# Moving the layernorms' constant and two feed-forward scales from GpSimd to VectorE

**Profiler page.** How to read it: one execution, slowest core, us unless ns; L and a number is a source line. 1 busy time by engine, 2 the same in 40 slices (tenths; PEclk the granted TensorE clock), 3 DMA queues, 4 the chain that set the end, 5 groups by cost and what they waited for, 6 DMA issues and landing times.

```text
span 105.2 us, 1863 instructions; the slowest of 8 cores (103.6 to 105.2 us)
## 1 busy us (share of the span) xinstructions
PE 69.6 (66%) x486; PEld 38.7 (37%) x486; DVE 78.3 (74%) x156; ACT 54.1 (51%) x96; POOL 58.7 (56%) x87
## 2 busy tenths in 40 slices
PE   3929976999796995940498924850399047579740
PEld 1308744353374733310134402410234027457320
DVE  0303426886899989824889879996999995899961
ACT  0792669964796999269856222235034026224110
POOL 6403100000095989997799899355873995996000
PEclk9999998555555579997559999587559985557995
DMA  1999999999990000000000000000000000000002
GB/s 28 183 235 281 305 327 364 321 308 288 295 380 19 0 0 3 0 0 0 0 0 0 9 0 0 0 0 0 0 0 0 0 0 0 0 9 0 3 0 100
DMA packets 2604, 9.10 MB, mean 86 GB/s; under 512 B 417, under 2 KB 1314, under 8 KB 1954
## 3 DMA queue, kind: packets, MB, share of 16 engines
q1 hardware_dynamic: 2160, 8.78, 27.2%
q10 hardware_dynamic: 434, 0.20, 0.7%
HBM read 8.72 MB, written 0.26 MB: 85 GB/s over the span
## 4 chain that ended last, share of the span: by engine, by line
DVE 24%; PE 23%; issue 20%; POOL 13%; ACT 10%; DMA 6%; DVEq 1%; SPq 1%; POOLq 1%; ACTq 0%
DMA ctxT<-in_ctxT 6%; PE bank L490 3%; DVE b_hq L1156 3%; PE bank L520 3%; PE bank L679 3%; DVE late L1212 3%; POOL w L317 3%; PE bank L551 3%; DVE late L1176 2%; DVE q L1091 2%; PE bank L527 2%; DVE soft L1055 2%; ACT raw L835 2%; PE bank L464 2%; PE bank L556 2%
## 5 line engine op out<-in xcount | busy, mean ns | idle before, releaser
L457 PE MATMUL bank<-zeros 128*128 128x512 bf16 x70 | 22.2, 465 | 1.8 <-POOL eps L269 1.8
L457 PEld LDWEIGHTS bank<-zeros 128*128 128x128 bf16 x70 | 7.9, 117 | 11.4 <-issue 8.0
L297 POOL TENSOR_TENSOR x_all<-x_all,tail 128x256 f32<-128x256 f32 x2 | 1.7, 831 | 18.3 <-DMA tail<-in_w_tail 18.3
L311 POOL TENSOR_TENSOR raw<-raw,q 128x512 f32<-128x512 f32 x8 | 11.1, 1402 | 1.3 <-DVE q L1096 1.3
L317 POOL TENSOR_TENSOR w<-raw,q 128x512 bf16<-128x512 f32 x8 | 9.9, 1255 | 0.0
L679 PE MATMUL bank<-d_xT,w 128*128 128x128 fp8e4 x64 | 6.9, 298 | 1.5 <-ACT d_xT L894 1.5
L1055 DVE TENSOR_TENSOR soft<-soft 128x512 f16<-128x512 f32 x8 | 6.7, 855 | 1.0 <-ACT soft L815 1.0
L679 PEld LDWEIGHTS bank<-d_xT,w 128*128 128x128 bf16 x64 | 6.4, 140 | 2.1 <-issue 2.0
L835 ACT ACTIVATE raw<-raw,winv 128x1024 f32<-128x1024 f32 x6 | 6.7, 1148 | 0.7 <-DVE winv L1078 0.7
L815 ACT ACTIVATE soft<-bank,pad_col 128x512 f32<-128x512 f32 x8 | 5.2, 682 | 2.7 <-PE bank L556 2.7
L996 DVE BATCH_NORM_STATS2 a_st<-x_all 128x6 f32<-128x256 f32 x2 | 0.9, 426 | 7.5 <-DMA x_all<-in_x 7.5
(11 more groups left out here) (161 smaller groups left out, 186.9 us busy)
## 6 DMA issues: line engine op xcount, KB each, us to landing
raw<-in_w_gating SPq DMA_DIRECT2D x1, 2048.0 KB, 21.4
raw<-in_w_gate SPq DMA_DIRECT2D x1, 1024.0 KB, 10.7
raw<-in_w_up SPq DMA_DIRECT2D x1, 1024.0 KB, 12.9
raw<-in_w_down SPq DMA_DIRECT2D x1, 1024.0 KB, 15.6
raw<-in_w_linear SPq DMA_DIRECT2D x1, 1024.0 KB, 23.9
lnw<-in_ln_w SPq DMA_DIRECT2D x1, 512.0 KB, 24.5
tail<-in_w_tail SPq DMA_DIRECT2D x1, 386.0 KB, 22.2
cb<-in_consts_b SPq DMA_DIRECT2D x1, 384.0 KB, 8.0
```

The costliest lines, as they stand in the source:

```text
L311: G.tensor_tensor(raw8[:, w, part], raw8[:, w, part], magic[w][:, part], ALU.add).then_inc(E["w_add"], 1)
L457: mm(bank[at][:], zeros[:, 0:P], zeros[:], start=True, stop=True)
```

**Timings so far.**

| | before |
|---|---|
| median of 3 runs | 106.72 us (106.57 to 107.21) |
| profiled execution | 106.78 us, its span on the slowest core 105.2 us |
| VectorE busy | 78.3 us (74%), 156 instructions |
| TensorE matmuls busy | 69.6 us (66%) |
| GpSimd busy | 58.7 us (56%), 87 instructions |
| ScalarE busy | 54.1 us (51%) |
| chain that ended last, by engine | VectorE 24%, TensorE 23%, issue 20%, GpSimd 13%, ScalarE 10%, DMA 6% |
| VectorE busy in 62 to 92 us | 26.77 of 30.00 us |

**Reference program.**

```python
def _layernorm(x, axis=-1, eps=1e-05):
    m = jnp.mean(x, axis=axis, keepdims=True)
    v = jnp.var(x, axis=axis, keepdims=True)
    return (x - m) / jnp.sqrt(v + eps)
...
    # first feed-forward; bit_linear quantizes x to 8 bits per row and w to -1, 0, 1
    h = jax.nn.silu(bit_linear(x, w_gate)) * bit_linear(x, w_up)
    h = rms_norm(h, ln_weight)       # weight * h * rsqrt(mean(h * h) + 1e-6)
    return bit_linear(h, w_down)
...
x = x + _L0_xattn_ref(_layernorm(x), ctx_2048, ctx_2048, mask, ...)
x = x + _L0_ffn_ref(_layernorm(x), ...)
x = x + _L1_xattn_ref(32, 64, 256, w, u, _layernorm(x), ctx_2048)
x = x + _L1_ffn_ref(_layernorm(x), ...)
```

**Modification.** The eight `variance` steps (two tiles in each of four layernorms) leave GpSimd and go to VectorE, each right behind `mean_and_variance`; the constant is now an immediate, and the tile `eps` goes. `b_scales` and `b_rms_scale` also go to VectorE, right behind `b_integers` of the same tile. The functions keep their semaphores.

```diff
--- before.py
+++ after.py
@@ -107,7 +107,6 @@
         zeros = sb("zeros", [P, 512], BF16)
         half = sb("half", [P, TILES])
         unread = sb("unread", [P, 4])
-        eps = sb("eps", [P, TILES])
         ones = sb("ones", [P, P])
         pad_col = sb("pad_col", [P, TILES])
 
@@ -265,8 +264,7 @@
             G = nc.gpsimd
 
             G.memset(zeros[:], 0.0)
-            G.memset(half[:], -0.5)
-            G.memset(eps[:], LN_EPS).then_inc(E["p_set"], 1)
+            G.memset(half[:], -0.5).then_inc(E["p_set"], 1)
             G.memset(k3[:, :, :, PARTS - 1, :], 0.0)
             G.memset(q3[:, :, :, PARTS - 1, :], 0.0).then_inc(E["p_set"], 1)
             G.memset(vbd[:], 0.0).then_inc(E["p_set"], 1)
@@ -281,10 +279,6 @@
             last.then_inc(E["p_set"], 1)
             pool.wait_ge(E["p_set"], 5)
 
-            def variance(t, s):
-                pool.wait_ge(E[f"{s}_aggr"], t + 1)
-                G.tensor_tensor(ln_ve[s][:, t:t + 1], ln_mv[s][:, t, 1:2], eps[:, 0:1], ALU.add).then_inc(E[f"{s}_ve"], 1)
-
             def root(t, s):
 
                 pool.wait_ge(E[f"{s}_ve"], t + 1)
@@ -316,16 +310,6 @@
                 part = slice(h * 512, (h + 1) * 512)
                 G.tensor_tensor(w8[:, w, part], raw8[:, w, part], magic[w][:, part], ALU.subtract).then_inc(E["w_8"], 1)
 
-            def b_scales(t):
-                pool.wait_ge(E["b_dq"], t + 1)
-                pool.wait_ge(E["w_scale"], 2)
-                G.tensor_tensor(bs[:, t, 4:6], bs[:, t, 1:2].broadcast_to([P, 2]), wsq[:, 0:2], ALU.mult).then_inc(E["b_cu"], 1)
-
-            def b_rms_scale(t):
-
-                pool.wait_ge(E["b_cu"], t + 1)
-                G.tensor_scalar(bs[:, t, 17:18], bs[:, t, 5:6], bs[:, t, 5:6], 1.0 / HID, ALU.mult, ALU.mult).then_inc(E["b_c2"], 1)
-
             def b_weigh(t):
 
                 pool.wait_ge(E["ld_lnw"], 16)
@@ -378,8 +362,6 @@
                 pool.wait_ge(E["c_Ev"], t + 1)
                 G.tensor_tensor(c_t1[:, t, 0, :, :], c_t1[:, t, 0, :, :], c_Ev[:, t, :, :], ALU.add).then_inc(E["c_v2"], 1)
 
-            variance(0, "a")
-            variance(1, "a")
             root(0, "a")
             root(1, "a")
             a_bias(0)
@@ -387,22 +369,16 @@
             a_bias(1)
             w_put_on(0, 0)
             w_put_on(0, 1)
-            variance(0, "b")
             root(0, "b")
             w_put_on(0, 2)
             w_put_on(0, 3)
             w_take_off(0, 0)
             w_take_off(0, 1)
             w_take_off(0, 2)
-            b_scales(0)
-            variance(1, "b")
             root(1, "b")
             w_take_off(0, 3)
-            b_scales(1)
-            b_rms_scale(0)
             b_weigh(0)
             b_mean_square(0, 0)
-            b_rms_scale(1)
             b_mean_square(0, 1)
             b_rms(0)
             w_put_on(1, 0)
@@ -415,7 +391,6 @@
             b_rms(1)
             w_put_on(1, 3)
             b_down_scale(1)
-            variance(0, "c")
             root(0, "c")
             w_take_off(1, 0)
             w_take_off(1, 1)
@@ -423,20 +398,17 @@
             c_key_exponent(0)
             w_put_on(2, 0)
             c_value_in(0)
-            variance(1, "c")
             root(1, "c")
             c_value_now(0)
             c_values(0)
             w_take_off(1, 3)
             c_key_exponent(1)
             c_value_in(1)
-            variance(0, "d")
             root(0, "d")
             c_value_now(1)
             c_values(1)
             w_put_on(2, 1)
             w_put_on(2, 2)
-            variance(1, "d")
             root(1, "d")
             w_put_on(2, 3)
             w_take_off(2, 0)
@@ -999,6 +971,10 @@
                 dve.wait_ge(E[f"{s}_bn"], t + 1)
                 V.bn_aggr(ln_mv[s][:, t, :], ln_st[s][:, t, :]).then_inc(E[f"{s}_aggr"], 1)
 
+            def variance(t, s):
+                dve.wait_ge(E[f"{s}_aggr"], t + 1)
+                V.tensor_scalar(ln_ve[s][:, t:t + 1], ln_mv[s][:, t, 1:2], LN_EPS, None, ALU.add).then_inc(E[f"{s}_ve"], 1)
+
             def normalise(t, s, dst):
                 dve.wait_ge(E[f"{s}_rstd"], t + 1)
                 V.tensor_scalar(dst[:, t, :], x_all[:, t, :], ln_mv[s][:, t, 0:1], ln_rs[s][:, t:t + 1],
@@ -1108,6 +1084,15 @@
                 dve.wait_ge(E["b_am"], t + 1)
                 V.tensor_scalar(bs[:, t, 1:2], bs[:, t, 0:1], ln_rs["b"][:, t:t + 1], QUANT_EPS, ALU.mult, ALU.max).then_inc(E["b_dq"], 1)
 
+            def b_scales(t):
+                dve.wait_ge(E["w_scale"], 2)
+                dve.wait_ge(E["b_dq"], t + 1)
+                V.tensor_scalar(bs[:, t, 4:6], wsq[:, 0:2], bs[:, t, 1:2], None, ALU.mult).then_inc(E["b_cu"], 1)
+
+            def b_rms_scale(t):
+                dve.wait_ge(E["b_cu"], t + 1)
+                V.tensor_scalar(bs[:, t, 17:18], bs[:, t, 5:6], bs[:, t, 5:6], 1.0 / HID, ALU.mult, ALU.mult).then_inc(E["b_c2"], 1)
+
             def b_inverse_scale(t):
                 dve.wait_ge(E["b_dq"], t + 1)
                 V.reciprocal(bs[:, t, 2:3], bs[:, t, 1:2]).then_inc(E["b_rc"], 1)
@@ -1255,9 +1240,11 @@
 
             statistics(0, "a", "ld_x0")
             mean_and_variance(0, "a")
+            variance(0, "a")
             a_centre(0)
             statistics(1, "a", "ld_x1")
             mean_and_variance(1, "a")
+            variance(1, "a")
             a_centre(1)
             a_keys_low(0)
             a_keys_low(1)
@@ -1293,6 +1280,7 @@
             a_sum(0)
             statistics(0, "b", "a_x1")
             mean_and_variance(0, "b")
+            variance(0, "b")
             a_inverse_sums(1)
             b_centre(0)
             a_normalise_heads(1)
@@ -1302,10 +1290,13 @@
             w_powers(1)
             b_factor(0)
             b_integers(0)
+            b_scales(0)
+            b_rms_scale(0)
             a_sum(1)
             statistics(1, "b", "a_x1")
             w_constants(1)
             mean_and_variance(1, "b")
+            variance(1, "b")
             b_centre(1)
             b_largest_of_x(1)
             b_scale(1)
@@ -1314,6 +1305,8 @@
             b_factor(1)
             b_gated(0, 1)
             b_integers(1)
+            b_scales(1)
+            b_rms_scale(1)
             b_weigh(0)
             b_largest(0)
             b_hidden_scale(0)
@@ -1330,6 +1323,7 @@
             statistics(0, "c", "b_x2")
             b_hidden_inverse(1)
             mean_and_variance(0, "c")
+            variance(0, "c")
             b_hidden_factor(1)
             b_hidden_integers(1, 0)
             normalise(0, "c", c_x)
@@ -1344,6 +1338,7 @@
             statistics(1, "c", "b_x2")
             c_state(0, 1)
             mean_and_variance(1, "c")
+            variance(1, "c")
             c_weights(0)
             c_state(0, 0)
             c_all_weights(0)
@@ -1358,6 +1353,7 @@
             statistics(0, "d", "c_x3")
             c_state(1, 1)
             mean_and_variance(0, "d")
+            variance(0, "d")
             c_weights(1)
             c_state(1, 0)
             c_all_weights(1)
@@ -1367,6 +1363,7 @@
             c_sum(1)
             statistics(1, "d", "c_x3")
             mean_and_variance(1, "d")
+            variance(1, "d")
             d_gated(0, 0)
             d_gated(0, 1)
             normalise(1, "d", d_x)
```

**After the run.** Faster: a run takes 0.9% less time than it did.

The change makes the kernel faster: 105.91 us median (105.46 to 106.76, 20 runs) against 106.94 us before (106.51 to 107.65, 20 runs). The ratio is 0.991, with a 95% interval of 0.989 to 0.994, so 0.6 to 1.1% less.

The account below looks back on a forecast made before the run. The prediction took the kernel, where the change acts first, as bound by order on GpSimd. Its terms, -1.6 us and +0.2 us, gave -1.4 us and so 105.3 us, range 104.3 to 106.6.

Parts of the forecast that it names:

- The mechanism: First feed-forward: the first SiLU's scales wait on GpSimd behind three take-offs, idling ScalarE 3.09 us; moving them ends this.
- The SiLU's start: First feed-forward: the SiLU's table load on ScalarE starts near 43.5 us in place of 45.77.
- The bound behind it, tile 1's root: First feed-forward: the root, still behind GpSimd's take-offs, binds next, 0.45 us earlier; gated products 1.2 and 2.0 us earlier.
- Tile 1's scales: First feed-forward: two scale instructions in VectorE's queue cost 0.5 to 0.6 us; hidden scale 1.5 to 1.8 us earlier.
- The later layernorms: Layernorms after the first feed-forward: each variance addition costs VectorE 0.2 to 0.3 us; 0 to 0.4 us loss in all.
- The sum: Whole kernel: -1.6 us and +0.2 us, so -1.4 us, giving 105.3 us.
- the likeliest case: Whole kernel: 105.3 us, faster by over 1%, chance 0.66; within 1% had 0.27.
- the forecast path: First feed-forward, SiLU's scales through gated products to the hidden scale, which comes 1.5 to 1.8 us earlier.
- The other side: VectorE's queue sets the end, about 12 times 0.3 us, TensorE's clock falls: 108.0 us; slower by over 1%: 0.07.

**Why the prediction was right in direction and too large by a third.**

**The mechanism: right.** The prediction said that the first SiLU's scales sit on GpSimd behind three take-offs of weight rounding, that ScalarE idles 3.09 us for them, and that this wait would go. It went to 0.98 us, ended by the gate matmul. That this is the main cause of the measured gain is shown by moving that one scale alone: 105.54 us, ratio 0.989 (0.984 to 0.994), against 0.991 (0.989 to 0.994) for the whole change, while the eight variance additions alone gave 1.000 (0.997 to 1.003).

**The SiLU's start: mis-sized.** The prediction kept the gate matmuls at their old time and let the table load start near 43.5 us, 2.3 us earlier than at 45.77. Counted from the first statistics of the first feed-forward, it started 1.07 us earlier (8.01 in place of 9.08). The integers of tile 0, which feed those matmuls, themselves came 1.04 us later (5.22 in place of 4.18). With the variances alone on VectorE they are at 5.22 too, with the scales alone at 4.18, so it is the addition ahead of them. It costs 0.29 us directly, and with it the bit test on weight exponents, an instruction of 128 x 2048, took 2.19 us in place of 1.44. On two cores after the change it took 1.30, and there the integers came at 4.47, later by the 0.29 alone. Before, the integers had over 2 us to spare, which is why the variances alone cost nothing there; once the scale was early they led the path.

**The bound behind it, tile 1's root: the step that failed.** The prediction took the root as bound by GpSimd's take-offs and 0.45 us earlier. It became bound by VectorE: GpSimd idled 1.23 us for VectorE's addition, and what uses the root started 0.29 us later (10.31 in place of 10.02). The prediction had charged nothing for the two scale instructions of tile 0, which stand ahead of tile 1's statistics and took 1.12 and 0.21 us there. With the four scale instructions alone moved, those statistics started 1.41 us later (6.95 in place of 5.54); with the additions as well, 2.45 later (7.99). The first gated product thus gained 0.43 us and not 1.2, the second 1.06 and not 2.0; the second now waits for ScalarE, which rounds a weight between the two SiLUs.

The 1.12 us of the scale deserve a look of their own, since a twin took 0.23. In this stretch GpSimd runs weight instructions of 128 x 512 back to back, and the two engines take turns. On core 1 the bit test started at 37.94, just behind a GpSimd instruction of 37.89 to 39.05, and ended at 40.13; GpSimd's next one, from 39.00, then took 2.14 us in place of 1.2; the integers ended at 41.30, 0.16 behind it, and the scale at 42.34, 0.04 behind the take-off of 41.10 to 42.30. Made as two of one column the scale took 0.20 us each, inside one GpSimd take-off (42.06 to 43.26 us on core 0 of that kernel). The Trainium skill, SBUF — State Buffer, section "Who interferes with whom", says that such an instruction in a mode that uses both ports takes the port pair that it shares with GpSimd, and that whichever engine starts second is fully blocked until the first has finished. By that page a `tensor_scalar` can be blocked in this way, and the trace agrees: 1.12 us against 0.23. The Trainium skill, VectorE: DVE Perf Modes, section "Mode 2×_2P — use both read ports for one tensor", asks for an outermost dimension that is not one and is even, or odd and the same in source and destination; the pair has an even one. That a single column escapes is shown here by the 0.20 us. The runs show the hold and its dependence on width; that the shared ports are its reason is the page's account.

**Tile 1's scales: right.** Forecast at 0.5 to 0.6 us in VectorE's queue, they took 0.51 (on core 1 the first starts at 48.11 us, what follows both at 48.62). The integers ahead of them took 0.66 us in place of 0.34, and together this ate 0.83 of the 1.06 us: the row maximum starts 0.23 us earlier. The hidden scale then gains 0.28 more, as it no longer waits for GpSimd (0.46 us before), and starts 0.51 us earlier, where 1.5 to 1.8 had been forecast.

**The later layernorms: the size right, the way wrong.** The prediction put each addition at 0.2 to 0.3 us where it stands in VectorE's queue, and up to 0.4 us of loss in all. In the recurrent block the stretch from the second statistics to the second exponent scan takes 6.26 us in place of 5.94. It does so in all three kernels with the additions on VectorE and in none of those without (5.94 and 5.93). But the addition's own time was gone two instructions later (0.02 us left); what became longer is one sum of 128 x 256, 0.88 us in place of 0.39. It now starts inside a GpSimd product, which without the addition ahead of it begins 0.52 us earlier behind the mean and variance. So the loss came from what the faster GpSimd ran into and not from the addition's own time. In the last layernorm the shorter hop gives 0.08 back: from its second statistics to the last sum 13.93 us in place of 14.01. In all, from the first statistics of the recurrent block to the last sum, the median of the cores is unchanged (42.53 before, 42.54 after), but the cores lie further apart: 42.36 to 42.70 before, 41.96 to 43.71 after. The core that ended last was the one at 43.71.

**The sum.** -1.4 us was forecast for the likeliest case, and -1.03 measured between the medians (-0.9 by the ratio). The time, 105.91 us, lies in the range of 104.3 to 106.6, but the likeliest case, faster by over 1%, did not come: the interval of 0.6 to 1.1% lies mostly within 1%. That the miss is no larger is in part luck: on the forecast path only 0.51 us of 1.5 to 1.8 came, and 0.32 more came behind it, in a stretch for which the prediction had nothing. The other side, in which twelve longer steps on VectorE outweigh the early SiLU, did not come either: the eight additions alone were no slower than before. Nor was TensorE's clock lower. Averaged over the spans of all cores, a mix of its two levels, it was granted 0.777 of 2.4 GHz after the change and 0.761 in the kernel before (the runs beside the experiments). From 90 to 96 us of the profiled executions, in the last feed-forward, it was 0.50 to 0.75 of 2.4 GHz before, and after 0.72 to 1.00 on seven cores and 0.50 on core 7. The higher clock isn't what made the kernel faster either: the additions alone had 0.774 and no gain, the four scales alone 0.762 and the gain of the whole change.

What stays open: from the hidden scale to the first statistics of the recurrent block the gain grows by another 0.32 us (medians of the cores, 23.02 against 23.85). There the two products of hidden integers took 1.77 us in place of 2.28 on six of the cores and 2.87 on cores 4 and 7, which points to the same blocking in another order, but no run isolated it. Open too is why the cores drift apart in the recurrent block: from its second statistics to the first of the last layernorm it takes 9.49 to 10.72 us in the three kernels with the additions on VectorE, and 9.85 to 9.87 on all cores of the three without. On core 1 after the change (10.72) VectorE waited 0.59 us for a matmul there, and a `tensor_scalar` of 128 x 256 then took 0.82 us in place of 0.28.

**What to carry to other kernels.**

Read a cross-engine wait by what stands ahead of the producer in its queue, not by the producer's own length: here an instruction of 0.19 us held ScalarE for 3.09, and moving it alone gave all that moving twelve gave. Then walk the path again with the wait gone: the next bound was the receiving engine's own queue, and every small thing put ahead of it there, free before, was paid in full. Where GpSimd streams wide tensors, price a VectorE instruction of one input by what GpSimd is doing at that moment, or make it one column wide. An engine that gets faster changes what its next instructions collide with: look at those too. Where the slowest core sets the time, look at each core: a median over cores can gain what the slowest one loses.

**What the runs showed of the hardware that had not been expected.**

- A `tensor_scalar` of 128 x 2 took 1.12 us while GpSimd ran 128 x 512 two-input instructions back to back, and 0.23 us when it fell between them. The same work as two of 128 x 1 took 0.20 us each in the first place.
- Here removing one hold moved it on: with the scale at 0.20 us the weight constants behind it took 1.29 us in place of 0.68. With the four scales alone moved they took 1.60, with the first scale alone 0.87, before the change 0.79.
- A dependent small instruction on VectorE starts 0.26 us behind a mean-and-variance instruction of 0.15. In the first feed-forward it moved the queue behind it by 0.29 us; in the recurrent block only 0.02 were left two instructions later.
- A two-input VectorE instruction of 128 x 256 took 0.88 us when it started inside a GpSimd product of 128 x 256, and 0.39 or 0.40 when it ended before that product began. The first was so in all 48 cases of the three kernels with the additions on VectorE, 0.14 to 0.15 us into the product, the second in all 48 of the other three.
- Cores of one execution fell into different orders of blocking: in the kernel after, cores 4 and 7 had the bit test at 1.30 us and the weight constants at 1.60, the others 2.19 and 0.68, and both started the recurrent block's first statistics at 24.27, with the median of the cores at 23.02.
